# The first norm's shift applied through bias terms, and the down projection by Strassen's scheme

## Chip, cores and metric

One Trainium2 chip, one program on all 8 of its cores. The metric is the device time of the slowest core, in microseconds (us), as the median of several runs. Engines: TensorE (PE), VectorE (DVE), ScalarE (ACT), GpSimd (POOL), SyncE (SP).

## What is computed

One adaLN transformer layer on x of 4 x 2048 tokens x 2048 features:

```python
mod = (silu(c) @ wmod).reshape(4, 6, 1, -1)          # sa, ca, ga, sb, cb, gb
h = layernorm(x) * (1 + ca) + sa
x = x + ga * attention(h, Wq, Wk, Wv, Wg, Wo)        # 16 heads of 128, three branches
h = layernorm(x) * (1 + cb) + sb
x = x + gb * ((gelu(h @ w_gating[0]) * (h @ w_gating[1])) @ w_linear)   # hidden 8192
```

The attention sums three branches (block means, the 8 best blocks of 64 keys, a sliding window), each weighted by a sigmoid gate of h @ Wg; q and k are rotated (rope). ga and gb are held away from zero.

## The kernel before

Two cores share a batch row: each holds all 2048 tokens for keys and values and does queries, attention and the feed-forward part for its own 1024. Activations lie transposed, features on partitions. `hT` (16 chunks of 128 features x 2048 tokens, bf16) is the normed input.

**Start.** SP loads x in sixteen pieces `xw` (four token windows of 512, four pieces each; three buffers). DVE casts them into `hT`, ACT squares them, PE sums both over features with a matrix of ones (`stats`). POOL loads `wmod` in 32 pieces (`wm0`, six buffers); `gemv` turns each four pieces into one chunk of 512 entries of mod, and DVE's `mod_out` takes it out of PSUM into `modv`. Eight such chunks (sa and ca) are needed here, in the order `MOD_ORDER`. DVE's `normalise` subtracts the mean and multiplies by rstd, `modulate` (L1127) applies 1+ca and sa. A *window* is 16 matmuls of 512 columns (K and Q of a head, 512 tokens) or 32 of 256 (V of two heads, 256 tokens). `UP_ORDER` lists the fourteen windows that run ahead of the attention stages: K and Q of head 0, V of heads 0 and 1. PE's program interleaves them with the statistics of x windows 2 and 3 and with the gate (128 matmuls of 48 columns, L699). ACT's `evac` copies a window out of PSUM (three copies for K and Q), DVE's `rope` rotates it, `kmean` makes the block means of K. Window i uses bank i % 2, so it waits for the evacuation of window i-2.

**Attention.** Sixteen stages, one a head. A stage is a list of slots that `_plan` writes out: score matmuls (W, S), C, T, VC, OT, and M, which does one more chunk of mod (16 matmuls, L764; eight buffers `wm`). Two PSUM banks serve the slots in turn, so slot n waits for ACT's exp of slot n-2. Between the slots PE works on the ten windows of the next heads (`STAGE_WINS`), spread in units over the slots (`el`, `share`). Weights for them come on the POOL queue: `kq_load` (three buffers), `v_load` (one), `mod_load`, in the order of the loop at L540.

**Output projection, second norm, feed-forward.** After Wo, the residual `x2`, and the second norm (statistics partly on POOL, L557 to L573), the hidden size of 8192 is done in four groups of 16 chunks of 128. The up projections (two weight matrices, so two turns v a pair of chunks) already use Strassen's scheme in Winograd's form: seven products p1 to p7 of eight 512-column matmuls each, instead of eight. Weight sums `ssum` (`sums`, four DVE adds a turn, one s_rdy), activation sums `tsum` (once), and `combine`, seven DVE adds a turn, which frees the banks. Eight banks go round in the order of the products. The down projection of a group (`down`, L925) is plain: for each of 16 output rows l and two halves of the tokens, 16 matmuls over the group's hidden chunks. DVE's `dn_out` (L1490) scales the bank by gb into `stage` (two buffers), POOL stores it with an accumulating DMA on outT.

POOL's queue in the feed-forward part (L610 on) issues loads and stores in this order, each behind its own wait: `u_load(hc)` (four buffers, freed a pair at a time), `l_load(i)` (four buffers; row i waits for row i-4), `acc_store(l)`.

```python
for dc in range(16):
    if dc == 4 and g < 3:
        for hc in range(16 * g + 16, 16 * g + 20): u_load(hc)
    l_load(16 * g + dc)
    if dc >= 4: acc_store(16 * g + dc - 4)
```

Of the kernel before, what the change touches and what calls it, by code (L numbers as in the profile page):

```python
# [21 lines left out]
LAG = 2  # L22
NE = 22
# [53 lines left out]
def _stage(ins):  # L77
# [18 lines left out]
    for core in range(8):  # L96
# [66 lines left out]
def _plan():  # L163
# [26 lines left out]
    for h, q in enumerate([pre] + stages + [[last]]):  # L190
# [58 lines left out]
def fp_at(v, name):  # L249
    return 7 * v + PROD[name]  # L250
# [9 lines left out]

BANKS_FREED = []
for _g in range(4):
# [3 lines left out]
    BANKS_FREED += [("dn_ev", _i + 1) for _i in range(32 * _g, 32 * _g + 32)]  # L266


def place(v, name):
    return 7 * v + PROD[name] - 1 + 32 * (pair_hc(v // 2) // 16)  # L270


def place_down(i):
    g = i // 32
    return 14 * (pairs_of(g)[-1] + 1) + i
MOD_ORDER = [4, 0, 5, 1, 6, 2, 7, 3]


def build_nc():
# [34 lines left out]
    for nm in ("c_ld", "cb_ld", "wg_ld", "silu_rdy", "silur_rdy", "xc_rdy", "sq_rdy", "st_ps", "var_rdy",  # L314
               "rstd_rdy", "mod_ps", "mod_ev", "gm_done", "h_own", "h_oth", "g_ps", "g_rdy",
# [1212 lines left out]
```

## Time and profile before

| | |
|---|---|
| median of 3 runs | 2500.79 us (2500.76 to 2500.98) |
| profiled execution | 2496.92 us |
| its span, slowest core | 2495.4 us (cores: 2488.9 to 2495.4) |
| PE busy | 2319.1 us, 93%, 13476 matmuls |
| DVE busy | 1235.6 us, 50% |
| ACT busy | 633.9 us, 25% |
| POOL busy | 324.6 us, 13% |
| chain that ended last | PE 83%, DVE 7%, DMA 6%, issue 3%, ACT 1% |

The span is the time from the first to the last instruction of the slowest core in one execution. Busy times overlap between engines. The chain follows the last instruction back, at each step to what released it, so an engine's share there says how long the end waited for it.

### The profile page before, as it was taken

To read this page: it belongs to the slowest core of one execution; us is meant where nothing else is said; L and a number is where in the kernel's file an instruction comes from. 1 tells how busy PE (TensorE), PEld (TensorE's weight loads), DVE (VectorE), ACT (ScalarE), POOL (GpSimd) and SP (SyncE) were. 2 spreads that over 40 slices of the span, in tenths; PEclk is the share of its full clock that TensorE was granted. 3 is DMA by queue.
4 is the path that set the end of the run, shared out by engine and by line. 5 is a ranking of instruction groups with operands and counts; after the bars stand their busy time and mean duration, and the time that the engine had idled before them with its cause. 6 is when DMAs were issued, how large, how long until landed. Compare 5 with 4: busy or idle time off the path is not lost.

```text
span 2495.4 us, 38927 instructions; the slowest of 8 cores (2488.9 to 2495.4 us)
## 1 busy us (share of the span) xinstructions
PE 2319.1 (93%) x13476; PEld 1219.2 (49%) x13476; DVE 1235.6 (50%) x2577; ACT 633.9 (25%) x1015; POOL 324.6 (13%) x479
## 2 busy tenths in 40 slices
PE   4456999999999999989989999999999999999998
PEld 1114566666666666644434444444444444444443
DVE  2427444455544445452856642566326672267621
ACT  3004444455544444451131100111001110011100
POOL 1110100110000001016700012000110001100011
PEclk8568899999999999989989999999999999999999
DMA  9992434354543434477614689356893478843577
GB/s 221 160 189 85 77 52 69 52 84 69 87 69 52 69 52 74 68 148 203 131 37 77 106 133 168 59 99 101 137 154 61 92 120 139 139 76 72 98 117 120
DMA packets 70030, 256.69 MB, mean 103 GB/s; under 512 B 8400, under 2 KB 8912, under 8 KB 58576
## 3 DMA queue, kind: packets, MB, share of 16 engines
q0 software_dynamic: 58896, 218.33, 54.0%
q1 hardware_dynamic: 10944, 35.87, 4.3%
q8 instruction: 115, 1.88, 0.3%
q14 instruction: 75, 0.61, 0.1%
HBM read 396.97 MB, written 41.94 MB: 176 GB/s over the span
## 4 chain that ended last, share of the span: by engine, by line
PE 83%; DVE 7%; DMA 6%; issue 3%; ACT 1%; DVEq 0%; POOL 0%; SPq 0%; ACTq 0%; POOLq 0%
PE pb L891 27%; PE pb L925 18%; PE pb L669 13%; PE pb L662 8%; DMA ARENA<-wmod 3%; PE pb L727 3%; PE pb L837 3%; PE pb L794 2%; PE pb L729 2%; DMA ARENA<-xw 2%; PE pb L878 2%; PE pb L764 2%; DMA ARENA<-wu 1%; DVE ARENA L1119 1%; DVE ARENA L1353 1%
## 5 line engine op out<-in xcount | busy, mean ns | idle before, releaser
L891 PE MATMUL pb<-ARENA 128*128 128x512 bf16 x3360 | 726.4, 379 | 3.1 <-DVE ARENA L1363 1.9
L891 PEld LDWEIGHTS pb<-ARENA 128*128 128x128 bf16 x3360 | 328.3, 98 | 400.7 <-issue 10.1
L925 PE MATMUL pb<-ARENA 128*128 128x512 bf16 x2048 | 442.7, 379 | 0.0
L1436 DVE TENSOR_TENSOR ARENA<-pb,ARENA 128x512 f32<-128x512 f32 x420 | 286.3, 688 | 208.8 <-PE pb L891 208.1
L669 PE MATMUL pb<-ARENA 128*128 128x512 bf16 x1536 | 374.2, 384 | 10.0 <-DVE ARENA L1127 10.0
L925 PEld LDWEIGHTS pb<-ARENA 128*128 128x128 bf16 x2048 | 200.4, 98 | 241.6
L1011 ACT ACTIVATE ARENA<-pb 128x512 bf16<-128x512 f32 x352 | 210.2, 598 | 314.5 <-PE pb L729 265.9
L1490 DVE TENSOR_SCALAR ARENA<-pb,modv 128x512 f32<-128x512 f32 x128 | 94.1, 749 | 337.8 <-DMA outT<-ARENA 188.2
L662 PE MATMUL pb<-ARENA 128*128 128x256 bf16 x2048 | 249.3, 273 | 0.0
L669 PEld LDWEIGHTS pb<-ARENA 128*128 128x128 bf16 x1536 | 147.1, 99 | 167.3 <-issue 19.0
L662 PEld LDWEIGHTS pb<-ARENA 128*128 128x128 bf16 x2048 | 197.5, 98 | 42.2
L1081 ACT ACTIVATE ARENA<-pb 128x512 f32<-128x512 f32 x60 | 35.9, 598 | 678.7 <-PE pb L891 437.1
L1090 ACT ACTIVATE ARENA<-ARENA 128x512 bf16<-128x512 f32 x120 | 75.8, 632 | 259.7 <-DVE ARENA L1436 259.7
L535 POOL DMA_DIRECT2D ARENA<-wmod x128 | 67.6, 560 | 526.4 <-PE pb L764 526.3
L727 PE MATMUL pb<-ARENA 128*128 128x512 bf16 (+3 forms) x384 | 124.1, 332 | 7.2 <-DVEq L1135 5.5
L586 POOL DMA_DIRECT2D ARENA<-wu x64 | 34.2, 538 | 704.0 <-PE pb L891 619.0
L794 PE MATMUL pb<-ARENA 128*128 128x129 bf16 x1152 | 114.2, 223 | 1.6 <-DVE ARENA L1277 1.6
L729 PE MATMUL pb<-ARENA 128*128 128x512 bf16 (+3 forms) x384 | 115.3, 322 | 0.0
L837 PE MATMUL pb<-ARENA 128*128 128x512 bf16 x512 | 111.0, 379 | 1.3 <-ACT ARENA L1026 1.3
L649 PE MATMUL pb<-ARENA 128*128 128x512 bf16 x128 | 52.3, 563 | 61.2 <-DMA ARENA<-wmod 40.0
L794 PEld LDWEIGHTS pb<-ARENA 128*128 128x128 bf16 x1152 | 90.0, 99 | 39.0 <-issue 3.3
L978 ACT ACTIVATE ARENA<-pb 128x512 bf16<-128x512 f32 x96 | 57.3, 597 | 161.4 <-PE pb L669 159.7
(134 smaller groups left out, 2040.0 us busy)
## 6 DMA issues: line engine op xcount, KB each, us to landing
ARENA<-wu POOLq DMA_DIRECT2D x64, 1024.0 KB, 11.6
ARENA<-wmod POOLq DMA_DIRECT2D x128, 256.0 KB, 10.7
ARENA<-wl POOLq DMA_DIRECT2D x64, 512.0 KB, 12.0
outT<-ARENA POOLq DMA_DIRECT2D x64, 512.0 KB, 9.5
ARENA<-wmod POOLq DMA_DIRECT2D x32, 512.0 KB, 21.0
ARENA<-xw SPq DMA_DIRECT2D x16, 1024.0 KB, 15.0
ARENA<-wk POOLq DMA_DIRECT2D x16, 512.0 KB, 20.3
ARENA<-wq POOLq DMA_DIRECT2D x16, 512.0 KB, 9.1
```

The lines of the kernel that those rows point to most:

```text
L662: mm = e.matmul(pjb(wi)[:, (u // 16) * 256:(u // 16) * 256 + 256], hT[:, dc, t * 128:(t + 1) * 128], wv_sb[:, dc, :], start=(dc == 0), sto ...
L669: mm = e.matmul(pjb(wi)[:], wqk_sb[:, (2 * h + (kind == "Q")) % 3, dc, :], hT[:, dc, w * 512:(w + 1) * 512], start=(dc == 0), stop=(dc == 15))
L727: mm = e.matmul(b[:, col:col + width], kr[:, hb, c * 128:(c + 1) * 128], qr[:, hb, j0 * 128:(j0 + nj) * 128], start=True, stop=False)
L729: mm = e.matmul(b[:, col + off:col + width], eexp[:, c * 128:(c + 1) * 128], T[:, hb, jm * 128:(j0 + nj) * 128], start=False, stop=True)
L794: mm = e.matmul(obk(j)[:, 0:129], pt[:, col + t * 128:col + t * 128 + 128], v_sb[:, vb, c, ho:ho + 129], start=False, stop=end)
L837: mm = e.matmul(pb[wob[i % 4]][:], wo_sb[:, dc, ec, :], oT[:, ec, hf * 512:(hf + 1) * 512], start=(ec == 0), stop=(ec == 15))
L891: mm = e.matmul(bank[:], lhs(k), rhs(k), start=(k == 0), stop=(k == 7))
L925: mm = e.matmul(bank[:], wl_sb[:, l % 4, hl, :], act[:, hl, hf * 512:(hf + 1) * 512], start=(hl == 0), stop=(hl == 15))
L1011: e.activation(P[:, s.e % NP_RING, :], b[:], AF.Exp, scale=KAPPA).then_inc(S["px"], 1)
L1090: e.activation(gel_sb[:, 4 * (p % 2) + k, :], cts[:, k, :], AF.Gelu_apprx_tanh).then_inc(S["ge"], 1)
L1436: e.tensor_tensor(out, pb[place(v, prod) % 8][:], other, ALU.add).then_inc(S["fv"], 1)
L1490: e.tensor_scalar(stage[:, l % 2, hf * 512:(hf + 1) * 512], pb[place_down(i) % 8][:], modv[:, 80 + dc:81 + dc], None, ALU.mult).then_inc(S ...
```

## The change

Two parts.

**First norm.** `MOD_ORDER` puts the four chunks of ca first. Ahead of the first windows only these four are computed, `hT` is normed and multiplied by 1+ca, and the windows run on it without the shift sa. mod pieces are 256 KB in eight buffers (`wm`) throughout. The first six windows (now with K of head 1) run interleaved, four feature chunks at a time, on six banks. The four chunks of sa come later, among windows 13 to 16. `bias` multiplies sa by the weights of K, Q (heads 0 and 1), V and the gate, with a replicated sa (`sarep`) as an operand; the results go through PSUM to `bsb`. They are added late: to k and q of heads 0 and 1, rotated, by DVE's `fix`; to v of heads 0 and 1 by POOL (`v_fix`); to the gate before its sigmoid (`gpre`). Then sa is added to `hT` itself for all later windows, ten of sixteen chunks on POOL, six on DVE (`HPOOL`), after the last of the 20 windows. All windows of head 1 run ahead of the stages; stage 0 keeps four V windows, spread over its slots from the fourteenth on.

**Down projection.** For each pair of output rows (turn d, eight a group) seven products of eight matmuls, as in the up projection: weight sums by `sums_d` into the same `ssum`, activation sums `ta`, `act` and `h2` by `first_act_sum` and `act_sums` within the up turns. `down_v` combines with three adds and four scalar_tensor_tensor that scale by gb too; `down_a` makes the scaled copies that they add. `stage` has four buffers. `l_load` waits for the whole turn two back.

```diff
-UP_ORDER = [("K", 0, 0), ("K", 0, 1), ("Q", 0, 0), ("Q", 0, 1), ("V", 0, 0), ("V", 0, 1), ("V", 0, 2),
-            ("V", 0, 3), ("K", 0, 2), ("V", 0, 4), ("V", 0, 5), ("K", 0, 3), ("V", 0, 6), ("V", 0, 7)]
+UP_ORDER = [("K", 0, 0), ("K", 0, 1), ("Q", 0, 0), ("Q", 0, 1), ("K", 1, 0), ("K", 1, 1),
+            ("V", 0, 0), ("V", 0, 1), ("V", 0, 2), ("V", 0, 3),
+            ("K", 0, 2), ("V", 0, 4), ("V", 0, 5), ("K", 0, 3), ("V", 0, 6), ("V", 0, 7),
+            ("K", 1, 2), ("K", 1, 3), ("Q", 1, 0), ("Q", 1, 1)]
...
+            if h == 0:
+                el = el[13:]
...
-MOD_ORDER = [4, 0, 5, 1, 6, 2, 7, 3]
+MOD_ORDER = [4, 5, 6, 7, 0, 1, 2, 3]
...
+        return pb[(0, 1, 4, 5, 6, 7)[wi]] if wi < 6 else pb[wi % 2]
+    def bank_turn(wi):
+        return wi - 1 if wi >= 8 else max(wi - 5, 0)
...
-                e.wait_ge(S["mod_ev"], 6)
+                e.wait_ge(S["m_part"], 22)
...
+        for k in range(4):
+            mod_load(k - 8)
+            if k < 3:
+                kq_load(k)
+        v_load(0)
+        kq_load(3)
+        e.wait_ge(S["xc_rdy"], 12)
+        for k in range(4, 8):
+            mod_load(k - 8)
         mod_load(0)
+        bv = bsb[:, 8:264].rearrange("p (a n) -> p a n", a=2).unsqueeze(1).broadcast_to([128, 4, 2, 128])
+        e.wait_ge(S["bsb"], 1)
+        e.wait_ge(S["win_ev"], v_last(0) + 1)
+        for w in range(4):
+            t = v_sb[:, 0, 4 * w:4 * w + 4, :].rearrange("p t (a n) -> p t a n", a=2)[:, :, :, 0:128]
+            e.tensor_tensor(t, t, bv, ALU.add).then_inc(S["v_fix"], 1)
+        e.wait_ge(S["win_ps"], NUP)
+        e.wait_ge(S["g_ps"], 1)
+        e.wait_ge(S["mod_ev"], 8)
+        for dc in range(HPOOL, 16):
+            e.tensor_scalar(hT[:, dc, :], hT[:, dc, :], modv[:, dc:dc + 1], None, ALU.add
+                            ).then_inc(S["hf_p"], 1)
         for h in range(16):
             if h < 15:
-                kq_load(2 * h + 3)
+                if h > 0:
+                    kq_load(2 * h + 3)
                 mod_load(h + 1)
             if h % 2 == 0 and h < 14:
                 v_load(h // 2 + 1)
...
         def l_load(i):
             if i >= 4:
-                if 2 * (i - 4) + 2 > 0:
-                    e.wait_ge(S["dn_ps"], 2 * (i - 4) + 2)
+                e.wait_ge(S["fp"], fpd_at((i - 4) // 2, "p3"))
...
                 l_load(16 * g + dc)
-                if dc >= 4:
+                if dc >= 4 and dc % 2:
                     acc_store(16 * g + dc - 4)
-            for dc in range(12, 16):
+                    acc_store(16 * g + dc - 5)
+            for dc in (13, 12, 15, 14):
...
+        def bias(cg):
+            bb = pb[7]
+            for dc in range(4 * cg, 4 * cg + 4):
+                for k, (kind, h) in enumerate((("K", 0), ("Q", 0), ("K", 1), ("Q", 1))):
+                    e.matmul(bb[:, 2 * k:2 * k + 2], kq_w(kind, h)[:, dc, :], sarep[:, dc, 0:2],
+                             start=(dc == 0 and k == 0), stop=False)
+                e.matmul(bb[:, 8:264], sarep[:, dc, :], wv_sb[:, dc, :], start=False, stop=False)
+                mm = e.matmul(bb[:, 264:312], sarep[:, dc, :], wg_sb[:, dc, :], start=False, stop=(dc == 15))
...
@@ pe_prog, ahead of the stages @@
+        for i in range(16, 32):
+            gemv(i)
+        for cg in range(4):
+            e.wait_ge(S["h_own"], 4 * cg + 4)
+            for wi in range(6):
+                for u in range(8 * cg, 8 * cg + 8, 2):
+                    proj(wi, u)
+        for wi in range(6, 10):
+            window(wi)
...
+        for k in range(8, 12):
+            stats(k)
         e.wait_ge(S["h_oth"], 16)
+        for wi in range(10, 13):
+            window(wi)
+        for k in range(12, 16):
+            stats(k)
+        for i in range(32, 40):
+            gemv(i)
         e.wait_ge(S["h_oth"], 32)
+        for wi in range(13, 16):
+            window(wi)
+            if wi == 14:
+                for i in range(40, 48):
+                    gemv(i)
+        for i in range(48, 56):
+            gemv(i)
+        bias(0)
+        bias(1)
+        for i in range(56, 64):
+            gemv(i)
+        window(16)
+        bias(2)
+        bias(3)
+        for wi in range(17, 20):
             window(wi)
...
@@ act_prog, ahead of the stages @@
+        for wi in range(13, 17):
+            evac(wi)
+        e.wait_ge(S["bsb"], 1)
+        e.activation(bsw[0:64], bsb[64:128, 0:8], AF.Copy)
+        e.activation(bsw[64:128], bsb[0:64, 0:8], AF.Copy).then_inc(S["bsw"], 1)
+        e.wait_ge(S["g_pre"], 1)
+        e.activation(gat[:], gpre, AF.Sigmoid).then_inc(S["g_rdy"], 1)
+        for wi in range(17, 20):
             evac(wi)
...
@@ dve_prog, ahead of the stages: rest(w), for x windows 2 and 3 @@
+                e.scalar_tensor_tensor(t, t, onepc[:, dc:dc + 1], rstd, ALU.mult, ALU.mult
+                                       ).then_inc(S["h_oth"], 1)
...
+        rope(16)
+        e.tensor_copy(bsb, pb[7][:, 0:312]).then_inc(S["bsb"], 1)
...
+        def fix(h):
+            for dst, n, c in ((kr, NT, 4 * h), (qr, OT, 4 * h + 2)):
+                t = dst[:, h, :]
+                ci(e.scalar_tensor_tensor(t, cos_sb[:, 0:n], bsb[:, c:c + 1], t, ALU.mult, ALU.add))
+                cw(e)
+                ci(e.scalar_tensor_tensor(t, sin_sb[:, 0:n], bsw[:, c:c + 1], t, ALU.mult, ALU.add))
+                cw(e)
+            e.engine_nop().then_inc(S["kq_fix"], 1)
+            for w in range(4):
+                kmean(h, w)
+
+        fix(0)
+        e.tensor_tensor(gpre.rearrange("p (j n) -> p j n", n=48), pb[6][:, 0:384].rearrange("p (j n) -> p j n", n=48),
+                        bsb[:, 264:312].unsqueeze(1).broadcast_to([128, 8, 48]), ALU.add).then_inc(S["g_pre"], 1)
+        for wi in range(17, 20):
+            rope(wi)
...
+        def sums_d(d, k):
+            l = 2 * d
+            if k == 1:
+                e.wait_ge(S[f"wl_{l % 4}"], 16 * (l // 4 + 1))
+                e.wait_ge(S[f"wl_{l % 4 + 1}"], 16 * (l // 4 + 1))
+            sum4(turn_d(d), wl_sb[:, l % 4], wl_sb[:, l % 4 + 1], k)
...
@@ pe_prog, down(d) @@
+            product(place_d(d, "p1"), lambda k: w(a, k), lambda k: act[:, k, 0:512])
+            e.wait_ge(S["s_rdy"], turn_d(d) + 1)
+            if q == 0:
+                e.wait_ge(S["ta_rdy"], g + 1)
+            product(place_d(d, "p6"), lambda k: sm(2, k), lambda k: tm(2, k))
...
@@ dve_prog, down_v(d); after_down(d, k) is sums_d(d + 1, k) within a group @@
+            e.tensor_tensor(u2s, pb[place_d(d, "p6") % 8][:], p1s[:, d % 2, :], ALU.add).then_inc(S["dv"], 1)
+            after_down(d, 1)
+            e.tensor_tensor(u3s, pb[place_d(d, "p7") % 8][:], u2s, ALU.add).then_inc(S["dv"], 1)
+            after_down(d, 2)
+            e.tensor_tensor(u2s, pb[place_d(d, "p5") % 8][:], u2s, ALU.add).then_inc(S["dv"], 1)
+            final(d, "c22", "p5", gb, cts[:, 1, :], 3, 2 * d + 1, 1)
+            after_down(d, 3)
+            final(d, "c11", "p2", ga, cts[:, 0, :], 2, 2 * d, 0)
+            final(d, "c21", "p4", gb, cts[:, 1, :], 3, 2 * d + 1, 0)
+            after_down(d, 4)
+            final(d, "c12", "p3", ga, cts[:, 2, :], 4, 2 * d, 1)
```

## Rows read from the trace of the kernel before

**Rows 1.** Busy time by stretch, us: engines, granted clock, DMA share, GB/s

```profile
...
100.00:200.00 100.00, 59.34 (x223) 22.65 (x222) 28.40 (x48) 15.12 (x18) 12.14 (x23) 0.63 0.95 182
200.00:300.00 100.00, 75.57 (x590) 46.94 (x589) 59.05 (x121) 34.94 (x50) 6.36 (x12) 0.86 0.33 67
...
```

**Rows 2.** The chain in order of time, a down projection: start us, us, what

```profile
...
1463.00 110.51 PE pb L925 x512
...
```

**Rows 3.** Timeline of PE: start us, us, what, count [idle before]

```profile
...
170.79 15.46 PE L669 MATMUL pb<-ARENA 128*128 128x512 bf16 x64 [3.86 <-DVE ARENA L1127]
...
230.15 3.40 PE L699 MATMUL pb<-ARENA 128*128 128x48 bf16 x128
...
256.32 7.15 PE L662 MATMUL pb<-ARENA 128*128 128x256 bf16 x64
...
325.81 0.22 PE L716 MATMUL pb<-ARENA 128*128 128x128 bf16 x1
...
```

**Rows 4.** Instructions by form in an up phase, 1878 to 2072 us

```profile
...
L1436 DVE TENSOR_TENSOR ARENA<-pb,ARENA 128x512 f32<-128x512 f32 x111 | 75.7, 688 | 56.3 <-PE pb L891 56.3
...
L1418 DVE TENSOR_TENSOR ARENA<-ARENA 128x1024 bf16<-128x1024 bf16 x15 | 10.2, 683 | 1.0 <-PE pb L891 1.0
...
```

**Rows 5.** DVE's instructions by form, 0 to 300 us

```profile
...
L1111 DVE SCALAR_TENSOR_TENSOR ARENA<-pb,ARENA 128x512 f32<-128x512 f32 x4 | 2.8, 692 | 0.4
...
L1190 DVE MEMSET ARENA<- 64x2048 bf16 x1 | 1.8, 1765 | 0.5 <-issue 0.5
...
```

**Rows 6.** ACT's instructions by form, 0 to 300 us

```profile
...
L978 ACT ACTIVATE ARENA<-pb 128x512 bf16<-128x512 f32 x10 | 6.0, 598 | 122.4 <-PE pb L669 122.4
...
L1001 ACT ACT_TABLE_LOAD x1 | 1.3, 1283 | 0.0
...
```

**Rows 7.** One wl load alone, issued at 1851.8 us

```profile
...
DMA to landing us min/median/max: 7.5/7.5/7.5
```

**Rows 8.** Four wl loads issued in a row behind wu

```profile
...
L594 POOL DMA_DIRECT2D ARENA<-wl x4: 535/552/567, 1721.1 to 1722.6; - x4
...
DMA to landing us min/median/max: 18.8/22.8/26.4
```

**Rows 9.** The twelve wl loads issued in the first down phase

```profile
...
DMA to landing us min/median/max: 7.7/12.7/15.3
```

**Rows 10.** Three outT stores with no load beside them, 1554 to 1569 us

```profile
...
DMA to landing us min/median/max: 5.3/5.3/5.4
```

**Rows 11.** Timeline of all engines, end of an up phase

```profile
...
2072.07 16.14 PE L925 MATMUL pb<-ARENA 128*128 128x512 bf16 x74
2072.34 0.69 DVE L1436 TENSOR_TENSOR ARENA<-pb,ARENA 128x512 f32<-128x512 f32 x1
...
2073.20 0.69 DVE L1442 TENSOR_TENSOR ARENA<-ARENA 128x512 bf16<-128x512 bf16 x1 [0.17 <-DVE ARENA L1436]
...
```

**Rows 12.** The eight wmod loads of stage 0, issued 277.7 to 281.4 us

```profile
...
DMA to landing us min/median/max: 6.3/10.6/14.7
```

**Rows 13.** DVE's timeline of the third statistics and norm

```profile
...
200.96 0.69 DVE L1107 TENSOR_SCALAR ARENA<-pb 128x512 bf16<-128x512 f32 x1 [2.14 <-PE pb L638]
...
215.00 5.26 DVE L1127 TENSOR_SCALAR ARENA<-ARENA,onepc,modv 128x512 bf16<-128x512 bf16 x16
...
```

**Rows 14.** POOL's instructions by form, whole run

```profile
...
L558 POOL COPY ARENA<-ARENA 128x512 f32<-128x512 f32 x2 | 1.2, 612 | 45.7 <-DVE ARENA L1334 45.6
...
```

**Rows 15.** POOL's timeline, stage 0

```profile
...
277.73 4.22 POOL L535 DMA_DIRECT2D ARENA<-wmod  x8 [20.17 <-PE pb L764]
...
```

**Rows 16.** The wv load issued at 281.9 us, behind those eight

```profile
...
DMA to landing us min/median/max: 20.9/20.9/20.9
```

**Rows 17.** POOL's timeline, adds without and with DVE's two-input work beside them

```profile
...
1138.01 1.27 POOL L561 TENSOR_TENSOR ARENA<-ARENA 128x512 f32<-128x512 f32 x1 [0.48 <-DVE ARENA L1334]
...
1207.85 1.52 POOL L561 TENSOR_TENSOR ARENA<-ARENA 128x512 f32<-128x512 f32 x1 [1.02 <-DVE ARENA L1334]
...
```

More of the change, by code:

```diff
@@ L22 @@
 LAG = 2
+HPOOL = 6
 NE = 22
@@ L246, in fv_at, with dv_at @@
     return 18 * (v // 2) + 7 * (v % 2) + FV[v % 2][name]
-def fp_at(v, name):
-    return 7 * v + PROD[name]
+DV = {"u2": 1, "u3": 2, "u4": 3, "c22": 4, "c11": 5, "c21": 6, "c12": 7}
+def dv_at(d, name):
+    return 7 * d + DV[name]
 def pairs_of(g):
@@ L265 @@
             BANKS_FREED += [("p1c", _v + 1)] + [("fv", fv_at(_v, _n)) for _n in ("u2", "u3", "u4", "c11", "c21", "c12")]
[L266 to L275, printed above, removed]
-MOD_ORDER = [4, 0, 5, 1, 6, 2, 7, 3]
+    for _d in range(8 * _g, 8 * _g + 8):
+        BANKS_FREED += [("da", 4 * _d + 2)] + [("dv", dv_at(_d, _n)) for _n in ("u2", "u3", "c22", "c11", "c21", "c12")]
+MOD_ORDER = [4, 5, 6, 7, 0, 1, 2, 3]
 def build_nc():
@@ L603, in acc_store @@
                 e.wait_ge(S["st_x"], 16 * NWO)
-            e.wait_ge(S["dn_ev"], 2 * l + 2)
+            e.wait_ge(S["dv"], dv_at(l // 2, "c21" if l % 2 else "c12"))
             dc = l % 16
-            e.dma_start(out=outT[dc * 128:(dc + 1) * 128, :], in_=stage[:, l % 2, :], accum_op=ALU.add
-                        ).then_inc(S[f"acc_{l % 2}"], 16)
+            e.dma_start(out=outT[dc * 128:(dc + 1) * 128, :], in_=stage[:, l % 4, :], accum_op=ALU.add
+                        ).then_inc(S[f"acc_{l % 4}"], 16)
         for hc in range(4, 16):
@@ L914, in fast @@
-            product(v, "p3", lambda k: sm(4, k), lambda k: h2[:, 8 + k, 512:1024])
-        def down(i):
-            l, hf = i // 2, i % 2
-            g = l // 16
-            vl = 2 * pairs_of(g)[-1] + 1
-            e.wait_ge(S[f"wl_{l % 4}"], 16 * (l // 4 + 1))
-            bank = take(place_down(i))
-            for hl in range(16):
-                if i % 32 < 2 and hl == 14:
-                    e.wait_ge(S["fv"], fv_at(vl, "x12" if hf else "x21"))
-                mm = e.matmul(bank[:], wl_sb[:, l % 4, hl, :], act[:, hl, hf * 512:(hf + 1) * 512],
-                              start=(hl == 0), stop=(hl == 15))
-            mm.then_inc(S["dn_ps"], 1)
+            product(place(v, "p1"), lambda k: w(a, k), lambda k: h2[:, k, 0:512])
@@ L937, in pe_prog @@
                 fast(2 * p + 1)
-            for i in range(32 * g, 32 * g + 32):
-                down(i)
+            for d in range(8 * g, 8 * g + 8):
+                down(d)
     def act_prog(e):
@@ L987, in act_prog @@
         ln_mid(1)
-        for wi in range(4):
+        for wi in range(8):
             evac(wi)
@@ L1174, in dve_prog, with mod_first @@
         normalise(1)
-        for m in range(8):
-            e.wait_ge(S["mod_ps"], 4 * (m + 1))
+        def mod_first(m):
+            e.wait_ge(S["m_part"], 8 * (m + 1))
             jc = MOD_ORDER[m]
@@ L1476, in fast_v @@
                 times(v, "c21", hb, 0)
-            if not last:
-                sums(v + 1, 4)
+            after_up(v, 4)
             e.wait_ge(S["fv"], fv_at(v, "u4"))
@@ L1503, in dve_prog @@
                 fast_v(2 * p + 1)
[L1504 to L1507 removed]
+            for d in range(8 * g, 8 * g + 8):
+                down_v(d)
     with nc.Block() as blk:
```

404 lines of the change are left out of this document (266 added, 138 removed).

## The prediction

> **What bounds the kernel now.** Read first the busy time of each engine by stretches of 100 us [rows 1]: TensorE (PE) is idle for 41 us of the second hundred and 24 us of the third. The chain in order of time shows the rest: from 300 us on PE is its own releaser nearly everywhere, and a down projection is one piece, 110.51 us for 512 matmuls, 215.8 ns each [rows 2]. So behind 300 us only fewer matmuls shorten the kernel, and whatever makes PE wait lengthens it. Ahead of 300 us waits are on the path: PE's timeline [rows 3] has the first window at 170.79, the last window's end at 256.32 + 7.15 = 263.5, and the first score of stage 1 at 325.81.
>
> A turn below is seven products of eight matmuls: 56 x 0.2158 = 12.1 us, 1.73 us a product.
>
> **Down projection.** Removed: 2048 matmuls become 32 turns of 56, 1792; 256 x 0.2158 = **-55.2 us**. Added on DVE for each turn: four weight sums at 0.68 us, three PSUM adds at 0.69 [rows 4], and four scalar_tensor_tensor, priced at the 0.69 us of the f32 form [rows 5]; back to back some 7 us of 12.1, hidden under PE. ScalarE (ACT) gets four copies of 0.60 [rows 6], hidden too. The removed scaling of 128 PSUM tiles was hidden: no gain.
>
> What isn't hidden is the **wait for wl**. Before, four slots held four rows and a load went out with each row done, three rows (3 x 110.51 / 16 = 20.7 us) ahead of use. Now both loads of turn d+2 wait for the last product of turn d, and DVE asks for them in `sums_d(d+2, 1)`, behind u2 of turn d+1, 3.5 us after the issue. One load alone lands 7.5 us after its issue [rows 7]; four issued together behind wu land at 18.8 to 26.4 us, and with their issues 1.5 us apart that is (26.4 + 1.5 - 18.8) / 3 = 3.0 us a load [rows 8]. A pair lands at 0.2 + 7.5 + 3.0 = 10.7 us. DVE stands until then, and what it still owes before PE may start p6 of turn d+2 is queued behind the wait: sums 1 to 4, u3, u4, c22, c11, c21, about 5.9 us. So s_rdy comes at 16.6 us, while PE wants it at 12.1 + 1.7 = 13.8: a 2.8 us stall in turns d2, d4 and d6. In the turns between, the loads leave at the normal time while PE is already late, so only some 0.5 us is left. Per group 3 x 2.8 + 3 x 0.5 = 9.9 us, four groups **+39.6 us**.
>
> For the ends of the price: if a pair lands like a single load (7.5 us), s_rdy is at 13.4 and the stall is nil. If it lands as late as the latest load of the old down phase, 15.3 us [rows 9], where loads and outT stores shared the queues, 4.6 us more in each of 12 places, +55 us. The old stores alone land in 5.3 us [rows 10]; a turn's two loads and two stores need some 12.4 us of the DMA engines (3.0 and, by the same half megabyte in SBUF, about 3.2 each), and a turn will take about 13.5, so I take the unloaded price. The Trainium skill, DMA: Bandwidth & Descriptors, section on the anatomy of one SWDGE DMA, gives about 2.0 us plus bytes over 436 GB/s: a megabyte would land in 4.4 us, a pair in about 7, and the stall would be nil. The 7.5 us row disagrees by 3 us; the page's rule is rival B below.
>
> **Start of each down phase.** Product p6 of the first turn also waits for ta_rdy, which needs the last x12. Today x12 ends at 2073.20 + 0.69, 1.8 us after the first down matmul at 2072.07 [rows 11]. Behind it now stand three sums of 1024 columns (0.68 each, one with a wait), to 4.2 us, where p6 could start at 1.7: **+2.5 us**, four times +10. The other activation sums fall into DVE's gap at the end of a turn. At the tail two stores end together instead of one: +1.2. Sum of the down part: -55.2 + 39.6 + 10 + 1.2 = **-4 us**.
>
> **First norm.** Only four of eight wmod chunks stand ahead of the first window. The DVE work up to the second normalise is unchanged, the memsets (two of 1.76 us and small ones, 6 us) now stand ahead of mod_first(0) [rows 5], so gemv 16 starts at about 92. Its eight slots are then refilled for gemv 24 to 31: a burst of eight lands between 6.3 and 14.7 us after issue [rows 12], the last issue is at about 98, and three xw loads leave the SP queue at 97 and share the engines (3 MB more, some 4 us): 116. First window **117, 54 us earlier**. I follow PE from there.
> - Six interleaved windows 22.4 us (16 matmuls at 0.216 each plus a slow start like the 15.46 for 64 [rows 3]); V windows 6 to 9 behind six evacuations of 1.8 us (three at 0.60 [rows 6]): +14.7; the gate 3.4 [rows 3]: 157.5.
> - Statistics of x window 2, with two squares behind each other: 164. From the last statistic to h_oth: from 200.96 to 215.00 + 5.26 in the trace, 19.3 us [rows 13]. The new form, 4 subtractions and 16 scalar_tensor_tensor, costs about the same at 0.62 each (5 us less if the bf16 form runs like tensor_tensor). PE has nothing else: 183.4.
> - Windows 10 to 12, 10.6; statistics 7; again 19.3, with only 3.5 us of gemv in it: 220.4. Before, the gate and three windows filled this gap.
> - Windows 13, 14 and gemv 40 to 47: 231. The wmod loads of gemv 48 to 55 leave as those run, the last lands 14.7 later: 246. Those of 56 to 63 leave one by one and the last lands 6.3 later: 253. Window 16, bias 2 and 3 (2 us): 259.
> - Then a chain with **window 19 at its end**: bsb and bsw 1.8; fix(0), 2 x 2.2 for K and 2 x 1.15 for Q, 6.9 in all (STT at one element a cycle, from 0.69 for 512 [rows 5]; half of it in a fast form), four kmeans at 0.79 and a cast 3.4; g_pre 0.6; then ACT's table load and sigmoid 1.8 [rows 6] and evac(17) 1.8, all in ACT's order ahead of it; window 19 needs that evacuation. With 3.6 for the window, all windows end at **279** against 263.5.
>
> From the last window to stage 1 the old kernel took 325.8 - 263.5 = 62.3 us, with ten windows in it. Now six of them are gone (-20.9 of PE work), but the four V windows sit behind a queue on POOL: ten tensor_scalar of 2048 columns that start after the last window, 2.4 us each (four times the 0.612 us of a 512-column copy [rows 14]), 24 us; then eight wmod issues 4.3 [rows 15]; then v_load(1), which lands 20.9 us after its issue behind those eight [rows 16]. V starts 49.2 us after the last window. PE is there after some 27 us (8 to the first slot, 18 for the thirteen slots without filler). With V 14.3 and 7.2 for the last slots: 70.7. So stage 1 comes at 279 + 70.7 = 349.7 against 325.8: **+24 us**. Ends of this price: POOL ops at half (12 us less) to the rate of its two-input adds, 1.27 us for 512 columns [rows 17] (26 more); the chain to 279, 15 less (fast STT in three places, xw not in the way) to 10 more. One row speaks against the low end: with DVE reading two inputs the same POOL add takes 1.52 us, not 1.27 [rows 17]. The Trainium skill, GPSIMD Engine Reference, Specifications, says GpSimd shares its SBUF interfaces with VectorE and contends with its two-input and 2-port instructions; at that factor the ten would take 29 us, sum +5, inside the range.
>
> **Sum:** +24 - 4 = +20 us. The profiled run was 2496.92 us (span 2495.4), the median 2500.79; on the median **2521 us**.
>
> **Ways it can go.** Measurement can tell about 0.2%, 5 us, from no change.
> - A, forecast, 0.60: both late waits as above, 2506 to 2550.
> - B, wl lands in time, 0.10: no turn stalls on it, only the 10 + 1.2 us are lost, down -44; 24 - 44 = -20: **2481**. The rows' form of it: the pair lands like one load, at 7.5 us. For it: the two loads overlap in their fixed part. Against: 3.0 us a load in the burst of four. It decides below 7.9 us for a pair (13.8 - 5.9).
> - C, the front pays, 0.12: fast STT and cheap POOL ops pull stage 1 forward by 30, front -6, down -4: 2491. For it: window work starts 54 us sooner. Against: the load of V still comes after all ten POOL ops.
> - D, stores queue ahead of loads, 0.08: 15.3 us per pair, +55: 2576. The old down phase's landings (median 12.7 [rows 9]) speak for it, the 12.4 us of DMA work in a turn of 13.5 against.
> - E, both sizes off so that they cancel, 0.10: 2496 to 2506.
>
> Faster: B and C, 0.22. Same: E, 0.10. Slower: A and D, 0.68. Left out of 2483 to 2550: D, half of B, a few hundredths of A's top.
>
> **What would show it.** First window matmul near 117; last window's end near 279, with window 19 waiting on ACT; the first V window of stage 0 released by the DMA of wv at about 328; ten POOL ops of 2.4 us; stage 1 at 350. Down groups near 108 us instead of 110.5, DVE's `sum4` waiting for the wl DMA in turns 2, 4, 6, PE's p6 then released by DVE, 2.8 us each; first p6 of each group 2.5 us late. The forecast is wrong if down groups take 97 to 100 us, or if stage 1 begins before 330.

## The result, and the profile after

Slower: ratio 1.040, 95% interval [1.037, 1.043], 2604.46 and 2598.67 us against 2500.79. The forecast was 2521, in a range up to 2550: the right side, by a fifth of the size. (The later runs are on four chips, where one kernel's times mostly fall into groups some 24 us apart; where times are compared below, the lowest group is meant, for the kernel before 2494 to 2501 us and 2497 in the middle, while each ratio is over all its undisturbed runs.)

The page of the changed kernel (span 2602.8 us, core 5, against 2495.4):

```profile
PE 2293.5 (88%) x13316; PEld 1201.2 (46%) x13316; DVE 1464.2 (56%) x2870; ACT 716.7 (28%) x1145; POOL 414.0 (16%) x525
...
L990 PE MATMUL pb<-ARENA 128*128 128x512 bf16 x5152 | 1138.0, 384 | 51.2 <-DVE ARENA L1626 32.2
...
```

L990 is `product`: all of Strassen's products, up and down. PE waited 51.2 us in it; and 5152 matmuls at the 0.2158 us of [rows 2] would be busy for 1111.8 us, not for 1138.0.

Its busy time by stretches, columns as in [rows 1], and last the fourth hundred of the kernel before:

```profile
100.00:200.00 100.00, 61.05 (x425) 32.35 (x424) 41.21 (x68) 25.09 (x30) 8.61 (x16) 0.78 0.63 142
200.00:300.00 100.00, 63.53 (x387) 32.65 (x384) 42.31 (x50) 13.20 (x19) 30.23 (x36) 0.80 0.54 85
300.00:400.00 100.00, 33.03 (x201) 18.89 (x202) 63.09 (x73) 18.41 (x30) 62.97 (x21) 0.62 0.25 42
```

```profile
300.00:400.00 100.00, 98.66 (x800) 66.69 (x799) 46.73 (x152) 48.44 (x83) 10.56 (x20) 1.00 0.39 59
```

The second hundred is no fuller than before, the third is 12 us emptier, and in the fourth, where the old kernel was long in its stages with 98.66 us of work for PE, PE has 33 us of it and POOL has 63. Two points split the loss: stage 1 begins at 415.53 instead of 325.81, and the first Strassen product of the up projection at 1404.5 instead of 1317.8. So the front costs 86.7 us; from there to the end it is 1198.3 us against 1177.6, **+20.7** where the forecast had -4.

PE's timeline, the places that answer to [rows 3]:

```profile
128.06 22.18 PE L741 MATMUL pb<-ARENA 128*128 128x512 bf16 x96
...
194.89 5.60 PE L741 MATMUL pb<-ARENA 128*128 128x512 bf16 x16 [19.88 <-DVE ARENA L1354]
...
234.26 6.38 PE L741 MATMUL pb<-ARENA 128*128 128x512 bf16 x16 [16.42 <-DVE ARENA L1354]
...
276.29 1.01 PE L702 MATMUL pb<-ARENA 128*128 128x512 bf16 x2 [0.23 <-DMA ARENA<-wmod]
...
394.00 2.29 PE L734 MATMUL pb<-ARENA 128*128 128x256 bf16 x10 [17.49 <-DMA ARENA<-wv]
...
415.53 0.22 PE L809 MATMUL pb<-ARENA 128*128 128x128 bf16 x1
```

The first window starts 43 us earlier than before, and all of it is given back: waits for the normalised x (L1354), for wmod, then for wv. POOL's timeline says what stood ahead of wv:

```profile
286.54 13.16 POOL L585 TENSOR_TENSOR ARENA<-ARENA 128x1024 bf16<-128x1024 bf16 x4 [8.16 <-DVE ARENA L1376]
...
313.95 57.13 POOL L590 TENSOR_SCALAR ARENA<-ARENA,modv 128x2048 bf16<-128x2048 bf16 x10 [14.24 <-PE pb L741]
371.04 4.30 POOL L566 DMA_DIRECT2D ARENA<-wmod  x8
375.27 0.60 POOL L559 DMA_DIRECT2D ARENA<-wv  x1
```

Ten shifts at 5.7 us each, eight wmod issues, then wv. And in the first down group, PE and then DVE:

```profile
1554.94 27.41 PE L990 MATMUL pb<-ARENA 128*128 128x512 bf16 x112 [3.50 <-DVEq L1654]
1586.31 26.92 PE L990 MATMUL pb<-ARENA 128*128 128x512 bf16 x112 [3.96 <-DVE ARENA L1626]
...
1958.31 12.25 PE L990 MATMUL pb<-ARENA 128*128 128x512 bf16 x56 [2.78 <-DVE ARENA L1626]
```

```profile
1580.38 0.69 DVE L1618 TENSOR_TENSOR ARENA<-ARENA 128x1024 bf16<-128x1024 bf16 x1 [7.76 <-DMA ARENA<-wl]
1580.99 0.68 DVE L1742 TENSOR_TENSOR ARENA<-pb,ARENA 128x512 f32<-128x512 f32 x1
```

The forecast's picture: DVE stands 7.76 us for the wl pair ahead of u3 (L1742) and all that follows it, and PE then waits for the fourth sum (L1626), in every second turn. The first wait, for ta_rdy (L1654), is there in all four groups, 3.5 us each. What was not forecast is that 112 matmuls behind such a wait take 27.4 or 26.9 us, not 24.3 (112 x 0.2158, and 0.16 until the last one has ended):

```profile
1555.00:1561.00 6.00, 6.00 (x15) 0.51 1.05 216
1561.00:1582.00 21.00, 20.99 (x99) 1.00 0.59 98
...
1958.50:1970.50 12.00, 12.00 (x56) 1.00 0.89 162
```

(PE's busy time, granted clock, DMA share and GB/s of three stretches.) Behind 3.50 us of waiting PE runs for 6 us at 0.51 of full speed, the 1.2 GHz level, then at 1.00; behind the 2.78 us at 1958.31 it kept 1.00.

### The profile page after: what moved, and what is told of

Read it like the earlier page. It is cut to its first block, busy times and chain, and to the rows that moved or that the text cites. A ratio compares the mean times of both kernels' runs of the same rounds, so it can differ in the third digit from the quotient of the medians.

```text
span 2602.8 us, 40091 instructions; the slowest of 8 cores (2584.0 to 2602.8 us)
## 1 busy us (share of the span) xinstructions
PE 2293.5 (88%) x13316; PEld 1201.2 (46%) x13316; DVE 1464.2 (56%) x2870; ACT 716.7 (28%) x1145; POOL 414.0 (16%) x525
## 4 chain that ended last, share of the span: by engine, by line
PE 73%; DVE 9%; DMA 8%; issue 6%; ACT 2%; POOL 1%; DVEq 0%; POOLq 0%; ACTq 0%; SPq 0%
PE pb L990 37%; PE pb L741 12%; PE pb L734 8%; DMA ARENA<-wl 4%; DMA ARENA<-wmod 3%; PE pb L936 2%; PE pb L820 2%; PE pb L891 2%; PE pb L822 2%; PE pb L977 2%; PE pb L861 2%; DVE ARENA L1547 1%; DMA ARENA<-wv 1%; DVE ARENA L1544 1%; DVE ARENA L1354 1%
## 5 line engine op out<-in xcount | busy, mean ns | idle before, releaser
L990 PE MATMUL pb<-ARENA 128*128 128x512 bf16 x5152 | 1138.0, 384 | 51.2 <-DVE ARENA L1626 32.2
L990 PEld LDWEIGHTS pb<-ARENA 128*128 128x128 bf16 x5152 | 507.2, 99 | 682.0 <-issue 98.0
L741 PE MATMUL pb<-ARENA 128*128 128x512 bf16 x1536 | 375.3, 386 | 53.5 <-DVE ARENA L1354 36.3
L741 PEld LDWEIGHTS pb<-ARENA 128*128 128x128 bf16 x1536 | 148.0, 99 | 215.8 <-issue 68.3
L734 PEld LDWEIGHTS pb<-ARENA 128*128 128x128 bf16 x2048 | 197.8, 98 | 61.7 <-issue 19.4
L566 POOL DMA_DIRECT2D ARENA<-wmod x192 | 103.0, 562 | 746.1 <-PE pb L861 511.7
L1618 DVE TENSOR_TENSOR ARENA<-ARENA 128x1024 bf16<-128x1024 bf16 x92 | 63.0, 685 | 113.1 <-DMA ARENA<-wl 111.1
L891 PEld LDWEIGHTS pb<-ARENA 128*128 128x128 bf16 x1152 | 90.1, 100 | 54.0 <-issue 20.6
L936 PE MATMUL pb<-ARENA 128*128 128x512 bf16 x512 | 111.0, 379 | 1.4 <-ACT ARENA L1139 1.3
L702 PE MATMUL pb<-ARENA 128*128 128x512 bf16 x128 | 43.8, 466 | 72.6 <-DMA ARENA<-wmod 45.7
L1289 DVE TENSOR_TENSOR ARENA<-ARENA 128x512 bf16<-128x512 bf16 x96 | 42.3, 440 | 109.9 <-ACT ARENA L1086 109.9
L1727 DVE SCALAR_TENSOR_TENSOR ARENA<-pb,modv,ARENA 128x512 f32<-128x512 f32 x128 | 93.7, 746 | 16.2 <-PE pb L990 16.0
```

What stands on the lines that cost most here:

```text
L566: e.dma_start(out=wm[:, i % 8], in_=wmod[MOD_ORDER[8 + k] if k < 0 else 8 + k, :, 2 * part:2 * part + 2, :]).then_inc(S[f"wm_{i % 8}"], 16)
L734: mm = e.matmul(pjb(wi)[:, (u // 16) * 256:(u // 16) * 256 + 256], hT[:, dc, t * 128:(t + 1) * 128], wv_sb[:, dc, :], start=(dc == 0), sto ...
L741: mm = e.matmul(pjb(wi)[:], kq_w(kind, h)[:, dc, :], hT[:, dc, w * 512:(w + 1) * 512], start=(dc == 0), stop=(dc == 15))
L891: mm = e.matmul(obk(j)[:, 0:129], pt[:, col + t * 128:col + t * 128 + 128], v_sb[:, vb, c, ho:ho + 129], start=False, stop=end)
L936: mm = e.matmul(pb[wob[i % 4]][:], wo_sb[:, dc, ec, :], oT[:, ec, hf * 512:(hf + 1) * 512], start=(ec == 0), stop=(ec == 15))
L990: mm = e.matmul(bank[:], lhs(k), rhs(k), start=(k == 0), stop=(k == 7))
```

## The experiments

**e1 and e2, each part alone.** e1 is the new FFN half (down projection, its stores, loads and sums) with the front of before; e2 the other way round.

> The front of before with the Strassen down projection alone. Theory (the two parts add up; read from the trace after the change, where the stretch from the first up projection to the end is 20.7 us longer than before): about 2521 us, ratio 1.008, with 26 us of halved-clock matmuls and 51 us of PE idle time in the down phase. Rival (the down part pays once the front is back, as the prediction's own sum of -4 us said): 2497 us, ratio 0.998.

> The new front with the plain down projection. Theory: the front carries the larger part, +87 us, so about 2587 us, ratio 1.035. Rival (the two parts disturb each other and the front alone costs what the prediction said, +24): 2525 us, ratio 1.010.

e1 took 2509.4 to 2515.2 us, ratio 1.0045 [1.0004, 1.0086], about 16 us over before; e2 2583.2 to 2584.6, ratio 1.030 [1.022, 1.039], 87 over. The sum, 103, is what the change costs (98 to 104): the parts add, and both rivals fall. (e1's 16 us are 5 less than its theory had.)

**e3, the sums moved** on DVE, on e1:

```
 def down_v(d):
     ...
-    after_down(d, 1)     # behind u2; 2 behind u3, 3 behind c22
     ...
     final(d, "c21", ...)
-    after_down(d, 4)
+    for k in range(1, 5):
+        after_down(d, k)
```

> As e1_down_only, with one move on VectorE: the four weight sums of the next turn stand behind the combination of the sixth product, not between the earlier combinations, so VectorE no longer waits for the wl transfer ahead of work that frees banks. Theory (the waits come from the sums' place in VectorE's queue): the s_rdy waits fall from about 37 us to under 10 us, most of the 26 us of halved clock goes with them, about 2475 us, ratio 0.990. Rival (the transfer itself is late for the matmuls, or queues behind the outT stores): the waits stay near 30 us, 2510 to 2520 us, ratio 1.006.

2490.6 to 2497.7 us, ratio 0.995 [0.989, 1.0005]: 16 to 22 us less than e1, not the 40 expected. DVE's own waits for wl ahead of the first sum fell from 105.5 us to 4.7, so the transfers are in time for sums in this place. PE's waits for L1491 (the fourth sum here) fell from 30.5 to 19.4 us only: the long ones went, but behind the sixth product even a prompt sum comes late, thirty times, mostly by 0.59 us. The four waits for ta_rdy (14.7 us) stayed, and with them the slow matmuls behind them. The place of the sums is a cause; moving them that far back makes a small wait of its own.

**e4, more work in the waits.** The first product of the even turns is computed twice into the same bank (its first result is overwritten):

```
-    for k in range(8):
+    for k in list(range(8)) * (2 if p1 of an even turn else 1):
```

> As e1_down_only, with the first product of every even turn (16 of 32) computed twice, 128 more matmuls of 0.216 us = 27.6 us of extra work, put where PE waits anyway. Theory (a wait of 2.2 us and more is followed by matmuls at half the clock; 26 us of it in the down phase): the waits shrink by 1.7 us each, those of over 3.4 us to under 2.3, and the halved matmuls go with them: 8 to 20 us faster than e1_down_only in spite of more work. Rival (the clock has another cause, the halving stays): no faster than e1_down_only, 0 to 8 us slower, because some of the waits in the last group are shorter than the filler.

2499.8 to 2504.2 us, 12 less than e1 with 27.6 us more to compute. The pages' lines of `product` in e1, e3 and e4 (of e4's 5280 matmuls 106 records are missing):

```profile
L911 PE MATMUL pb<-ARENA 128*128 128x512 bf16 x5152 | 1132.9, 383 | 52.5 <-DVE ARENA L1491 30.5
```

```profile
L911 PE MATMUL pb<-ARENA 128*128 128x512 bf16 x5152 | 1128.3, 381 | 41.0 <-DVE ARENA L1491 19.4
```

```profile
L911 PE MATMUL pb<-ARENA 128*128 128x512 bf16 x5174 | 1141.6, 380 | 30.4 <-DVE ARENA L1491 9.9
```

The missing records count as idle time in e4's line. Its waits that have a releaser add up to 24.3 us, e1's to 52.2. How much of the rest is slow clock is read from PE's timeline, here one stretch of e1 and one of e4 (120 matmuls, of which 117 are recorded):

```profile
1497.90 26.90 PE L911 MATMUL pb<-ARENA 128*128 128x512 bf16 x112 [3.90 <-DVE ARENA L1491]
```

```profile
1511.84 26.06 PE L911 MATMUL pb<-ARENA 128*128 128x512 bf16 x117 [1.00 <-DVE ARENA L1491]
```

The first is 2.6 us over 112 x 0.2158 + 0.16, the second nothing over 120. Over the whole feed-forward part nine stretches of e1, behind waits of 2.9 to 3.96 us, are 17 us over in this way; of e4 only two, behind waits of 2.12 us, 3.4 together. In e3 it is 10 us, all behind the four waits for ta_rdy. So the filler took away 28 us of waits and 13 us of slow clock for 27.6 us of work, 13 in all, as measured: the slow stretches follow from the waits, not from the products or the transfers. The length of 2.2 us in the theory did not come out as a border: waits of 2.12 us were followed by a slow stretch here, and one of 2.78 us above was not.

**g1 and h3, the down part mended.** On e1: two sums behind the fifth product's combination and two behind the sixth's; earlier loads; another order in each group's first turn.

```
-    e.wait_ge(S["fp"], fpd_at((i - 4) // 2, "p3"))
+    e.wait_ge(S["fp"], fpd_at((i - 4) // 2, "p4" if i % 2 else "p2"))
...
+PROD_0 = {"p1": 1, "p5": 2, "p2": 3, "p6": 4, "p7": 5, "p4": 6, "p3": 7}   # q == 0
```

> The front of before and the Strassen down projection with three edits: the weight sums stand on VectorE behind the combination of the fifth product (two of them) and of the sixth (two); each wl slot is loaded again once its last product has been computed (the fifth for one, the sixth for the other) and not after the seventh; and in the first turn of each group the fifth and the sixth in order, which need nothing of the last up turn's sums, come second and third. Theory (the down part lost its gain to the placing of these waits and to the halved clock behind them): PE idle in the down turns falls from 51 us to under 5, no matmuls at half the clock, so about the 55 us of 256 fewer matmuls are kept: 2445 to 2455 us, ratio 0.981. Rival (the transfers, now earlier, collide with the outT stores, and the waits return as DMA waits): 2475 to 2490 us.

> The kernel of g1_down_best once more, for a tighter interval. Theory: 2468 to 2471 us where the kernel before has 2496 to 2500, ratio 0.988 to 0.990. Rival (g1's two low runs were chance): ratio 0.993 and over.

g1 2468.2 and 2470.7 (ratio 0.986 [0.974, 0.997]); h3 2467.2 to 2468.0, ratio **0.990 [0.986, 0.993]**: 29 us faster than the kernel before, 45 than e1. That lies between theory (2445 to 2455 us) and rival (2475 to 2490). g1's page, its timeline of PE, and DVE's:

```profile
L913 PE MATMUL pb<-ARENA 128*128 128x512 bf16 x5152 | 1116.8, 379 | 23.9 <-DVE ARENA L1499 13.0
```

```profile
1493.21 24.33 PE L913 MATMUL pb<-ARENA 128*128 128x512 bf16 x112 [1.79 <-DVE ARENA L1499]
```

```profile
1489.42 0.69 DVE L1491 TENSOR_TENSOR ARENA<-ARENA 128x1024 bf16<-128x1024 bf16 x1 [2.25 <-DMA ARENA<-wl]
```

No matmul at half the clock is left and no wait over 1.9 us, but 24 us of waits stand, in pieces of 0.3 to 1.9 us, 13.0 for the fourth sum and 7.2 for ACT's scaled copy of p1, which waits for DVE in its turn. The rival is partly right: DVE waits for wl ahead of the first sum again, 20.2 us in 19 places, and the long waits of PE for the fourth sum stand behind such places (1.79 us behind 2.25 here). Between 1480 and 1560 us a load now lands 9.0 to 13.6 us after its issue, 11.2 in the median, where in the changed kernel it was 6.5 to 10.8 and 7.8 in the first down group. The stores too take 12.6 us in the median, not 9.7. So loads and stores do slow each other when they stand closer together. What each of g1's three edits is worth was not tried.

**f1 to f3, stage 0**, on e2. f1 on DVE ahead of its first slot, f2 on POOL, then f3:

```
+e.wait_ge(S["hf_p"], 16 - HPOOL)          # f1

+v_load(1)                                 # f2, and not in the loop over stages
+kq_load(4)
 for dc in range(HPOOL, 16):
     e.tensor_scalar(hT[:, dc, :], ...)
```

> As e2_front_only, but VectorE waits ahead of stage 0's first slot until POOL has finished its ten shifts, so each shift runs with VectorE silent (the ordering alone is new; about 50 us slower in all). Theory (POOL's tensor_scalar at 128x2048 bf16 is itself slow): each still takes 5.5 to 5.7 us, ten of them 57. Rival (VectorE's work beside it stretches it): each takes about 2.4 to 3 us, ten of them 24 to 30.

```profile
L570 POOL TENSOR_SCALAR ARENA<-ARENA,modv x10: 5427/5427/5437, 308.1 to 356.9; 128x2048 bf16<-128x2048 bf16 x10
```

5.43 us each with DVE silent (min, median and max in ns), so the price is POOL's own; DVE beside it adds 5%. One part missed: the whole, of which there is one time, took 2585.8 us, no longer than e2, and not 50 more. The trace says why: in e2 PE waits 20.01 us for wv ahead of the first V window, in f1 4.07, so the slots that DVE held up had that much room.

> As e2_front_only, with the transfers of the second pair's V weights and of the third K weights issued on POOL ahead of the ten shifts, not behind them and the eight wmod transfers. Theory (POOL's queue order costs the landing of wv, 20 us, the shifts the rest): the first window of stage 0 starts with the end of the shifts, 18 to 25 us less than e2, 2560 to 2566 us. Rival (stage 0 is bound by the shifts and VectorE alone): 0 to 5 us less, 2580 us.

2559.2 to 2560.9 us: 24 less, as the theory said. wv's 20 us of landing now passes beside the shifts.

```
-HPOOL = 6
+HPOOL = 16
-    if h == 0 and 4 <= n < 4 + HPOOL:       # one shift a slot
+    if h == 0 and 4 <= n < 12:              # two
```

> As e2_front_only, with all sixteen shifts on VectorE, two in each of slots 4 to 11 of stage 0, none on POOL. Theory (the ten shifts at 5.7 us on POOL, and VectorE's own instructions held up meanwhile, carry about 40 us of the +87): each shift takes 0.75 to 0.9 us on VectorE, 35 to 45 us less than e2, 2540 to 2550 us. Rival (VectorE becomes the bound of stage 0, the ten more there cost what POOL's cost): under 15 us less, over 2569 us.

```profile
L1430 DVE TENSOR_SCALAR ARENA<-ARENA,modv x16: 682/746/753, 326.3 to 344.9; 128x2048 bf16<-128x2048 bf16 x16
```

2537.8 to 2539.6 us, 45 less than e2: the same shift takes 0.75 us on DVE, and DVE doesn't become the bound.

**f4, g2, g3 and h1, ahead of stage 0.** f4 is f2 and f3 together with ACT's evacuations of windows 17 to 19 ahead of the sigmoid. g2 moves products of wmod on PE, two blocks of eight pieces; g3 moves the V bias from POOL to DVE; h1 moves a third block as well.

```
+for wi in range(17, 20): evac(wi)          # f4
 e.wait_ge(S["g_pre"], 1)
 e.activation(gat[:], gpre, AF.Sigmoid)...
-for wi in range(17, 20): evac(wi)
...
-for w in range(4): e.tensor_tensor(t, t, bv, ALU.add)    # g3, POOL
+for w in range(4): e.tensor_tensor(t, t, bv, ALU.add)    # g3, DVE, behind g_pre
...
+    for i in range(32, 40): gemv(i)        # g2
     e.wait_ge(S["h_oth"], 16)
     ...
-    for i in range(32, 40): gemv(i)
+    for i in range(40, 48): gemv(i)        # g2
+    for i in range(48, 56): gemv(i)        # h1; shift_first(4), (5) ahead of rest(3) on DVE
     e.wait_ge(S["h_oth"], 32)
     ...                                    # 40 to 47 and 48 to 55 no longer behind windows 14 and 15
```

> f2 and f3 together, and ScalarE evacuates windows 17 to 19 ahead of the gate's sigmoid and not behind it. Theory (three places in a row on the path: window 19 behind the gate, the shifts, wv): 60 to 70 us less than e2, 2515 to 2525 us, still 15 to 25 us over before, from the late first window (128 against 171 us, but 6.6 us of bias matmuls, the stalls for h_oth and the fixes behind it). Rival (once the shifts are gone another wait sets stage 0, for example the last rotary windows on VectorE): 40 to 50 us less, about 2540 us.

> As f4_front_all, with the products of wmod chunks 32 to 39 ahead of the wait for the ninth to twelfth x chunks' normalisation, and those of 40 to 47 ahead of the wait for the last, not behind them, so that the eight-slot ring turns while PE idles. Theory (the shift's last chunks were late: from 245 to 277 us PE followed wmod transfers, while the DMA engines stood idle from 187 to 214 and from 220 to 245 us): 15 to 22 us less than f4, 2511 to 2518 us. Rival (x's transfers or VectorE's normalisation set the time anyway): 0 to 5 us less.

> As g2_wmod_early, with the V bias (four additions of 128x1024) on VectorE behind the gate's sum, not on POOL beside the first rotary fix. Theory (POOL's additions and VectorE's hold each other up: the first fix took 13.9 us beside them, the second, alone, 7.3): 5 to 7 us less for the fix, 2.8 us more for the additions on VectorE, so 3 to 5 us less than g2. Rival (no contention, the first fix is slow for another reason): 2 to 3 us more than g2.

> As g3_vfix_dve, with the products of wmod chunks 48 to 55 ahead of the wait for the last x chunks' normalisation as well, and VectorE's unpacking of the first two shift groups ahead of that normalisation. Theory (the last wmod chunk, landing at 263 us, sets window 16, the bias and all behind it): it lands at about 248, and the whole is 10 to 16 us less than g3 (2519 us), 2503 to 2509 us. Rival (the windows, the bias products and the fix set the time, about 25 us from h_oth on): 0 to 4 us less.

f4: 2533.0 and 2539.8 us. About 51 less than e2 at best, 5 less than f3: the rival's size. With the shifts on DVE, wv's place is worth little more. g2: one time in the lowest group, 2523.7, 9 less than f4, between theory and rival: pieces 32 to 47 of wmod came early, but the last sixteen still ran behind windows 13 to 15. g3: 2519.1 to 2520.4, 4 less, theory, as far as g2's one time carries it. h1: 2502.9 to 2505.8, another 16, ratio 1.002 [0.9995, 1.004], theory; that is some 6 us over before. The first rotary fix in e2, with POOL's four V additions beside it, and in g3, without them:

```profile
282.08 3.72 DVE L1327 SCALAR_TENSOR_TENSOR ARENA<-ARENA 128x2048 bf16<-128x2048 bf16 x1 [0.69 <-ACT ARENA L1083]
285.90 3.96 DVE L1329 SCALAR_TENSOR_TENSOR ARENA<-ARENA 128x2048 bf16<-128x2048 bf16 x1
```

```profile
273.36 2.35 DVE L1321 SCALAR_TENSOR_TENSOR ARENA<-ARENA 128x2048 bf16<-128x2048 bf16 x1 [0.69 <-ACT ARENA L1077]
275.82 2.35 DVE L1323 SCALAR_TENSOR_TENSOR ARENA<-ARENA 128x2048 bf16<-128x2048 bf16 x1
```

**g4 and h2, all of it mended.** The changed kernel with g1's and g3's edits, then with g1's and h1's.

> The change as given, with the edits of g1_down_best and of g3_vfix_dve together. Theory (front and down part add up): g1 plus what g3 stands over the kernel before, about 2460 us. Rival (the two interact): over 10 us away from that sum.

> As h1_shift_chain, with the down part of g1_down_best. Theory (the parts add): h1 less 27 us, 2476 to 2482 us. Rival: over 10 us from that.

g4: 2489.4 to 2494.0 us. The 2460 named was g1 as it had been hoped for, and left out the front's 22; by the measured g1 the sum is 2468.2 + 22 = 2490, so the parts add. h2: 2477.6 and 2479.5, ratio 0.992 [0.989, 0.995], as expected. The new front still costs h2 some 10 us against h3: even mended, the late shift gains nothing here.

## Why the prediction was wrong

The direction held; both sums were too small, the front's by 63 us and the down part's by 25.

**Down projection: -4 forecast, +20.7 in the trace.** The waits had the causes given: wl pairs landing after up to 10.8 us (10.7 forecast) and DVE standing for them ahead of u3, mostly in every second turn, and ta_rdy. Their sum was right to half a microsecond, and that is partly luck. Of the 51.2 us found, 1.9 stand ahead of the first up product, as they did before the change; for wl it was 35.1 us where 39.6 were forecast, for ta_rdy 14.0 (3.5 each, not 2.5) where 10 were, and in the last group nearly every turn waited, mostly 1 to 2 us. The step that failed is "256 x 0.2158 = -55.2": it took for granted that PE's other 5152 matmuls keep 0.2158 us each when stalls are put between them. They took 26.2 us more (1138.0 - 1111.8): 22 of it in the ten stretches at the 1.2 GHz level behind waits of 2.2 to 3.96 us, the rest mostly 0.16 us at each of 23 interruptions, until the last matmul has ended. -4 + 26 = +22 is the result. e1 and e4 show the slow part by itself. [Rows 1] and [rows 3] had the sign of it: a granted clock of 0.63 in the second hundred, and a first window of 15.46 us for 64 matmuls that need 13.8, behind a wait of 3.86 us. The forecast used this in the front ("a slow start") and not where it put sixteen new long waits. The estimate of 4.4 us after the Trainium skill, DMA: Bandwidth & Descriptors, section on the anatomy of one SWDGE DMA, took a wl load for a megabyte. The profile has 512 KB for each, for which the same rule would give 3.2 us (an estimate), further still from the 7.5 us of [rows 7], and the measurement decides.

**Stage 0: from the last window to stage 1, 70.7 forecast, 101.9 found** (415.53 less 313.65, the end of window 19). The mis-sized term is "2.4 us each (four times the 0.612 us of a 512-column copy)": the ten took 57.1 us, 33 more. The upper bound, from POOL's two-input adds [rows 17], was 5.1 us, still below the 5.43 that one takes undisturbed (f1). The rest held: wv landed 18.3 us after its issue (20.9 forecast), and its place behind ten shifts and eight issues was the path (f2). That DVE would be held up in turn was not counted; as long as PE waits for wv it costs nothing (f1). The Trainium skill, GPSIMD Engine Reference, 4.1 Engine selection, calls one-input work on GpSimd roughly line-rate; the same instruction took 5.43 us there and 0.75 on VectorE, and the measurement decides.

**Ahead of stage 0: last window's end at 279 forecast, 313.65 found, +34.7.** Three terms of it make 31. The first window came 11 us late (128.06), behind the last wmod chunks, and the stalls for h_oth ended 11 and 14 us late with it. The **wmod chain** cost 10 more: "246 ... 253" for gemv 55 and 63 was 264 and 277. The eight slots turn over only when PE comes to them, and the transfers stood still meanwhile, as the DMA view of 180 to 280 us shows in forty slices of 2.5 us (GB/s):

```profile
GB/s 314 351 251 152 0 0 56 364 7 0 0 0 0 0 0 88 146 190 210 194 11 0 0 7 0 0 2 96 161 143 157 161 159 147 166 166 175 161 176 189
```

Next to nothing moves from 202 to 217 us and from 232 to 245 us; then PE follows one transfer after the other (waits of 0.2 to 1.6 us, L702). g2 and h1 took 25 us out of this stretch by moving nothing but PE's order (and, in h1, two small blocks of DVE). Last, the **fix**: 6.9 us forecast, 13.9 found beside POOL's additions, 7.3 alone. The other 4 us are spread; 1.5 of them is window 19, whose 16 matmuls took 5.10 us behind a wait of 17.18.

**What each part of the front was worth**, from the runs, of 87 us: shifts on POOL 45, wv's place and the gate's 5, pieces 32 to 47 of wmod 9, the V bias on POOL 4, pieces 48 to 55 16; 6 to 8 stay, and what these consist of was not tried. The shares hold in this order: wv's place alone, with the shifts still on POOL, was worth 24 (f2).

Rival C had the front at -6 and B the down part at -44: neither mechanism showed. D's price (loads behind stores, 15.3 us a pair) didn't appear either: within the down groups a load landed in 10.8 us at the latest. It showed in part once the loads went out earlier (g1).

## What to carry to other kernels

Price a stall on PE at its length and the slow matmuls behind it: here 51 us of waits cost 26 us more, 22 of them in slow matmuls, and placing them better was worth 45 us where the matmuls saved are worth 55. A wait goes behind the work that frees others (e3). Reloading a slot at its last reader (the fifth and sixth product) and not at the end of the turn was part of the best down kernel; its own share is open. Work moved to an idle engine needs a row of that very form on that engine: "idle" POOL took seven times as long as busy DVE, and every transfer queued behind it moved with it. A ring of slots turns only as fast as its reader passes, so put the reads into stalls that are there anyway.

## What the chip showed that was not expected

- Tensor_scalar at 128x2048 bf16 with a pointer scalar: 5.43 us on POOL alone, 2.65 ns a column, where the f32 copy [rows 14] takes 1.2; on DVE 0.75.
- While POOL runs such an instruction, some of DVE's stand for much of it. In the changed kernel's stage 0:

```profile
348.08 3.39 DVE L1438 TENSOR_TENSOR dsc<-dsc,gat 128x3 f32<-128x3 f32 x1
...
353.99 5.84 DVE L1490 TENSOR_SCALAR ARENA<-ARENA,modv 128x2048 bf16<-128x2048 bf16 x1
```

The first works on three columns and takes 0.16 us at 370.92, the second 0.75 alone. The Trainium skill, SBUF — State Buffer, on its two separate sides, has GpSimd and those VectorE instructions that have two SBUF inputs or run in a 2-port mode take a shared pair of ports by an exclusive lock for a whole instruction. The trace agrees in part. The second began beside a shift that POOL ran from 353.18 to 359.28, and ended 0.55 us behind it. The first ended at 351.47, 1.7 us ahead of the shift beside it (347.34 to 353.18), and took 3.39 us in each of three such places (POOL's spans are rough, but the three are alike): it was held up, but not until the shift's end.
- The granted clock fell behind waits of 3.5 and 3.96 us in the down phase and stayed at 1.00 behind one of 2.78. Behind waits of 2.21 and 2.31 us 112 matmuls took 26.1 and 26.0 us, 1.7 more than at full clock; behind two others of 2.24 and 2.30 us 56 took their full-clock 12.25. What makes the difference stays open.
